# Conditioner and expert kernel: inputs laid out on the host instead of turned by TensorE, and setup work placed elsewhere

## The diff under test

The host hands over five more inputs: x by unit with its features on the partitions, fc1, fc2 and the per-sequence weights turned, and all per-partition biases in one array. The originals are still loaded where the router's fold and the final copy of x need them. TensorE no longer turns anything in the conditioner; ScalarE and VectorE make the high and low halves directly from the loaded tiles in SBUF. fc1 comes in four loads of 256 columns each, and the first layer of unit 0 waits for each in turn. The router's fold is placed at steps 5 and 6 of unit 0, and its bias part gets its operand from VectorE copies (before: four TensorE turns and a ScalarE copy). Two of the six portions of fc2 have their high half made by ScalarE, four by VectorE. GpSimd splits the first expert's W1 after the scatters of units 0 and 1, and W2 after those of 2 and 3 (before: both ahead of all scatters). The idle products at the start go from 24 to 40.

```diff
+        fc1t = wraw[0][:, 0, :].rearrange("p (k h) -> p k h", k=KD)
+        fc2t = wraw[0][:, 1, 0:C * SHARED].rearrange("p (c s) -> p c s", c=C)
+        expt = wraw[1][:, 1, (1 + B) * HID - C * D:].rearrange("p (b c s) -> p b c s", b=B, c=C)
...
@@ -255,27 +261,39 @@
         @block.sync
         def _(sp):
             def load_x(v):
-                wait_past(sp, tr_done, v)
-                sp.dma_start(xu[:, 0:J, 0:D],
-                             x_rows[bass.ds(v * UNIT, UNIT)].rearrange("(j p) d -> p j d", p=P)
-                             ).then_inc(x_landed, 16)
-
-            fc1_rows = fc1_w.rearrange("(c p) d -> p c d", p=P)
-            sp.dma_start(fc1raw[:, 0:C // 2, :], fc1_rows[:, 0:C // 2, :]).then_inc(fc1_landed[0], 16)
+                wait_past(sp, xlo_done, v)
+                sp.dma_start(xcols, x_turned[bass.ds(v, 1)].rearrange("a p j d -> p (a j) d")).then_inc(x_landed, 16)
+
+            def load_fc1(g):
+                at = slice(2 * g * P, (2 * g + 2) * P)
+                sp.dma_start(fc1t[:, :, at], fc1_turned[:, :, at]).then_inc(fc1_landed[g], 16)
+
+            load_fc1(0)
             load_x(0)
-            sp.dma_start(fc1raw[:, C // 2:C, :], fc1_rows[:, C // 2:C, :]).then_inc(fc1_landed[1], 16)
-
+            for g in range(1, C // 2):
+                load_fc1(g)
+            sp.dma_start(fc2t[:, :, :], fc2_turned[:, :, :]).then_inc(fc2t_landed, 16)
+            sp.wait_ge(tok_landed, 16)
+            which = [sp.value_load(tok_sb[0:1, b:b + 1], min_val=0, max_val=NCOND - 1) for b in range(B)]
+
+            def load_exp(b):
+                sp.dma_start(expt[:, b], exp_turned[bass.ds(which[b], 1)].rearrange("a p c s -> p (a c) s")
+                             ).then_inc(expt_landed[b], 16)
+
+            load_exp(0)
+            load_x(1)
+            for b in range(B):
+                sp.dma_start(cbx[SHARED - P:P, b:b + 1], exp_b[bass.ds(which[b], 1), :].rearrange("a q -> q a")
+                             ).then_inc(cbx_landed, 16)
+                sp.dma_start(cbias[:, b, SHARED:D],
+                             exp_b[bass.ds(which[b], 1), :].rearrange("a q -> (a q)").partition_broadcast(P)
+                             ).then_inc(bias_landed, 16)
             sp.dma_start(fc2raw[:, 0, :], fc2_w[0:P, :]).then_inc(fc2_landed[0], 16)
-            sp.wait_ge(tok_landed, 16)
             for b in range(B):
-                which = sp.value_load(tok_sb[0:1, b:b + 1], min_val=0, max_val=NCOND - 1)
                 sp.dma_start(fc2raw[0:SHARED - P, 1 + b, :], fc2_w[P:SHARED, :]).then_inc(fc2_landed[b], 16)
                 sp.dma_start(fc2raw[SHARED - P:P, 1 + b, :],
-                             exp_w[bass.ds(which, 1)].rearrange("a q h -> (a q) h")).then_inc(fc2_landed[b], 16)
-                sp.dma_start(cbias[:, b, SHARED:D],
-                             exp_b[bass.ds(which, 1), :].rearrange("a q -> (a q)").partition_broadcast(P)
-                             ).then_inc(bias_landed, 16)
-            load_x(1)
+                             exp_w[bass.ds(which[b], 1)].rearrange("a q h -> (a q) h")).then_inc(fc2_landed[b], 16)
+            load_exp(1)
...
-            sp.wait_ge(set_tr, 2 * KD)
+            sp.wait_ge(set_lo, C // 2)
             load_raw(0, 0)
-            sp.wait_ge(fc2_landed[1], 32)
-
             sp.dma_start(out[0:N], x_rows).then_inc(out_set, 16)
             sp.wait_ge(fill_ready, 2)
             sp.dma_start(out[N:N + WIDE].rearrange("(j p) d -> p j d", p=P), fill[:, :, 0:D]).then_inc(out_set, 16)
-
+            load_x(2)
             sp.dma_start(b2bc[:, :, :], b2.partition_broadcast(P)).then_inc(b2_landed, 16)
-            load_x(2)
-            load_raw(1, 0)
             load_x(3)
             sp.wait_ge(fold_mm, 7)
             load_raw(0, 1)
-            for v in range(4, 6):
-                load_x(v)
+            load_x(4)
+            sp.wait_ge(set_lo, C // 2 + 6)
+            load_raw(1, 0)
+            load_x(5)
             load_raw(1, 1)
...
-            split_first(0)
-            split_first(1)
-
             def scatter(v, q):
                 hold(slots_done, v + 1)
                 for k in range(2):
@@ -415,9 +431,13 @@
                         pool.indirect_dma_start(xs[:, :], bass.IndirectOffsetOnAxis(ap=idx[q][:, k, j:j + 1], axis=0),
                                                 xrow[q][:, j, :], None).then_inc(scattered[q], 16)
 
-            with pool.Fori(0, NV, 2) as v:
+            for v in range(0, NV, 2):
                 for q in range(2):
                     scatter(v + q, q)
+                if v == 0:
+                    split_first(0)
+                if v == 2:
+                    split_first(1)
...
+                if isinstance(v, int) and v == 0 and c % 2 == 0:
+                    pe.wait_ge(set_lo, c // 2 + 1)
...
             def fold_router(n, half):
 
-                pe.wait_ge(bias_ready, 2)
+                if half == 0:
+                    pe.wait_ge(fc2_landed[max(n - 1, 0)], 32 if n == 2 else 48)
+                if n == 0 and half == 0:
+                    pe.wait_ge(small_landed, 32)
                 for c in range(half * C // 2, (half + 1) * C // 2):
                     mm = nc.tensor.matmul(FOLD[:, (n * C + c) * E:(n * C + c + 1) * E], fc2raw[:, n, c * P:(c + 1) * P],
                                           wg_sb[:, min(n, 1), :], start=True, stop=True)
                 mm.then_inc(fold_mm, 1)
...
-                    if not back:
-                        if c == 3:
-                            pe.wait_ge(set_lo, 2 * KD)
-                        if 2 <= c < 2 + C // 2:
-                            turn_fc2(c - 2)
-                        if c == 3:
-                            turn_cbias()
-                        if 4 <= c < 6:
-                            fold_router(0, c - 4)
-                        if 6 <= c < 8:
-                            fold_router(1, c - 6)
-                        if c == 7:
-                            fold_bias()
+                    if not back and 5 <= c < 7:
+                        fold_router(c - 5, 0)
+                        fold_router(c - 5, 1)
+                    if not back and c == 7:
+                        fold_bias()
                     if c == LAG and not route and back:
-                        pe.wait_ge(set_lo, 2 * KD + C // 2)
+                        pe.wait_ge(set_lo, C // 2 + 4)
                         pe.wait_ge(fold_ready, 1)
-                    if not route and back and c in (2, 4):
-                        turn_fc2(C // 2 + c // 2 - 1)
                     if not route and back and 4 <= c < 6:
                         fold_router(2, c - 4)
-                    if c == 3 and not last:
-                        turn_x(v + 1)
...
             pe.wait_ge(const_ready, 1)
-            keep_clock(3)
-            pe.wait_ge(ident_ready, 1)
-            for h in range(2):
-                pe.wait_ge(fc1_landed[h], 16)
-                for k in range(KD):
-                    turn_setup([fc1raw[:, 4 * h + t, k * P:(k + 1) * P] for t in range(4)])
-                if h == 0:
-                    turn_x(0)
-
-            pe.wait_ge(small_landed, 64)
-            nc.tensor.transpose(rL[:, 0:C + E * C], brow[:, :], ident[0:C + E * C, 0:C + E * C]).then_inc(bias_tr, 1)
-            pe.wait_ge(set_lo, KD)
+            keep_clock(5)
             cond_body(0, 0, back=False, route=False)
             cond_body(1, 1, route=False)
...
-            act.dma_start(brow[0:C, :], fc1_b.rearrange("(c p) -> c p", p=P)).then_inc(small_landed, 16)
-            act.dma_start(brow[C:C + E * C, :], b1.rearrange("e (c p) -> (e c) p", p=P)).then_inc(small_landed, 16)
-            for k in range(KD):
-                act.dma_start(wg_sb[:, k, :], wg[k * P:(k + 1) * P, :]).then_inc(small_landed, 16)
+            act.dma_start(biasT[:, :], bias_turned[:, :]).then_inc(small_landed, 16)
+            act.dma_start(wg_sb[:, :, :], wg.rearrange("(k p) e -> p k e", p=P)).then_inc(small_landed, 16)
...
-            def hi_x(v, parity, n_rows=UNIT):
-                act.wait_ge(tr_done, v + 1)
+            def hi_x(v, parity):
+                act.wait_ge(x_landed, v * 16 + 16)
                 wait_past(act, s1_done, C * (v - 1))
-                dst = xT[:, parity if isinstance(parity, int) else bass.ds(parity, 1), 0]
-                if not isinstance(parity, int):
-                    dst = dst.rearrange("p o k t -> p (o k) t")
-                nc.scalar.activation(dst[:, :, 0:n_rows], xps[:, :, 0:n_rows], ACT.Copy).then_inc(xhi_done, 1)
+                nc.scalar.activation(xT[:, parity, 0, :, 0:UNIT], xcols, ACT.Copy).then_inc(xhi_done, 1)
...
+            def fc1_hi(g):
+                act.wait_ge(fc1_landed[g], 16)
+                at = slice(2 * g * P, (2 * g + 2) * P)
+                nc.scalar.activation(fc1T[:, 0, :, at], fc1t[:, :, at], ACT.Copy).then_inc(set_hi, 1)
+
+            def fc2_hi(n):
+                act.wait_ge(fc2t_landed, 16)
```

(160 more changed lines are left out.)

72 lines of the change are left out of this document (13 added, 59 removed).

## The program it belongs to

```python
# conditioner: the last 64 output columns use the weights chosen for each sequence
h = gelu(x @ fc1_w.T + fc1_b)                       # exact gelu
shared   = h @ fc2_w.T + fc2_b                      # 192 columns
expert_x = h @ experts_w[indices].T + experts_b[indices]   # 64 columns
xt = concatenate([shared, expert_x], axis=-1).reshape(B * L, D)
# mixture of experts
G, I = top_k(sigmoid(xt @ Wg), 2)
h = gelu(einsum('nd,edf->enf', xt, W1) + b1)        # tanh gelu
y = einsum('enf,efd->end', h, W2) + b2
out = x + sum over the 2 chosen experts of G * y
```

## The kernel as it stood

| what | before |
|---|---|
| median of 3 runs | 410.62 us (410.29 to 410.75) |
| profiled execution, own time | 412.24 us |
| span of the profile | 410.5 us |
| TensorE matmul busy | 365.1 us, 89% of the span |
| TensorE weight load busy | 358.2 us, 87% |
| ScalarE busy | 244.2 us, 59% |
| VectorE busy | 227.1 us, 55% |
| GpSimd busy | 119.6 us, 29% |
| mean granted TensorE clock | 0.964 of full |

### Profiler output for the unedited kernel

One profiled execution on the slowest core, in us unless ns is written; L12 is line 12 of the kernel. 1 busy time (PEld: TensorE's weight loads), 2 busy tenths in 40 slices (PEclk: granted clock), 3 DMA queues, 4 the chain that ended last, 5 costly groups with the idle time before them and its releaser, 6 DMA issues.

```text
span 410.5 us, 11422 instructions
## 1 busy us (share of the span) xinstructions
PE 365.1 (89%) x2995; PEld 358.2 (87%) x2996; DVE 227.1 (55%) x630; ACT 244.2 (59%) x524; POOL 119.6 (29%) x108
## 2 busy tenths in 40 slices
PE   6999989999997556699999699999999999999950
PEld 5999989999987556599999599999999999999940
DVE  3353776555656441766677765557645544666530
ACT  3645656666641053877779876678766666687500
POOL 2060542233335200041231542123432113305151
PEclk9979999999999995999999999999999999999985
DMA  7991405121112674672558583326732223303042
GB/s 224 317 358 46 125 28 169 65 79 54 55 41 94 185 215 133 206 202 60 135 147 226 139 211 59 60 32 174 167 60 54 56 37 54 65 0 38 0 53 26
DMA packets 33353, 45.66 MB, mean 111 GB/s; under 512 B 2762, under 2 KB 29714, under 8 KB 33170
## 3 DMA queue, kind: packets, MB, share of 16 engines
q1 hardware_dynamic: 25072, 35.28, 27.3%
q0 software_dynamic: 7584, 9.85, 15.1%
q10 hardware_dynamic: 674, 0.24, 0.4%
HBM read 31.87 MB, written 15.59 MB: 116 GB/s over the span
## 4 chain that ended last, share of the span: by engine, by line
PE 71%; DMA 8%; issue 6%; DVE 5%; SPq 2%; POOL 2%; ACT 2%; DVEq 1%; POOLq 1%; ACTq 1%
PE hps L634 22%; PE yps L642 20%; PE hps L460 11%; PE yps L471 11%; PE xps L480 3%; DMA out_rows<-ysb,yidx 3%; DMA raw<-in_L_cond_fc_w 2%; DMA raw<-in_L_ffn_W 2%; DMA expert_rows<-fill 1%; PE yps L499 1%; PE rL L526 1%; ACT g L871 1%; POOL out_rows L443 1%; POOL out_rows L428 1%; SPq L323 1%
## 5 line engine op out<-in xcount | busy, mean ns | idle before, releaser
L932 DVE TENSOR_TENSOR hT<-g,hT 128x256 fp32r<-128x256 f32 (+1 forms) x200 | 90.7, 457 | 109.7 <-ACT hT L874 73.8
L634 PE MATMUL hps<-xT,w1s 128*128 (+1 forms) x816 | 135.3, 301 | 16.4 <-issue 8.3
L634 PEld LDWEIGHTS hps<-xT,w1s 128*128 128x128 f32 x816 | 115.4, 190 | 20.6 <-issue 18.5
L642 PE MATMUL yps<-w2s,hT 128*128 (+1 forms) x888 | 127.6, 282 | 0.5 <-DVE hT L932 0.5
L428 POOL DMA_INDIRECT out_rows<-ysb,yidx x39 | 64.7, 1659 | 191.8 <-DVE yidx L1177 184.8
L642 PEld LDWEIGHTS yps<-w2s,hT 128*128 128x128 f32 x888 | 116.0, 189 | 0.7 <-DVE hT L932 0.7
L871 ACT ACTIVATE g<-hps,biasT 128x256 f32<-128x256 f32 (+1 forms) x136 | 68.4, 503 | 60.8 <-PE hps L634 58.2
L874 ACT ACTIVATE hT<-g 128x256 fp32r<-128x256 f32 (+1 forms) x136 | 61.1, 450 | 4.3
L460 PE MATMUL hps<-xT,fc1T 128*128 128x256 f32 x384 | 58.5, 294 | 0.0
L471 PE MATMUL yps<-fc2T,hT 128*128 (+1 forms) x384 | 57.3, 291 | 1.3 <-DVE rows L955 1.3
L460 PEld LDWEIGHTS hps<-xT,fc1T 128*128 128x128 f32 x384 | 52.8, 201 | 0.0
(11 more groups left out here) (135 smaller groups left out, 248.8 us busy)
## 6 DMA issues: line engine op xcount, KB each, us to landing
raw<-in_L_ffn_W SPq DMA_DIRECT2D x16, 1024.0 KB, 6.7
xu<-expert_rows SPq DMA_DIRECT2D x17, 397.5 KB, 3.3
expert_rows<-fill SPq DMA_DIRECT2D x8, 397.5 KB, 5.5
xu<-in_x SPq DMA_DIRECT2D x8, 256.0 KB, 2.8
raw<-in_L_cond_fc_w SPq DMA_DIRECT2D x3, 512.0 KB, 7.4
b2bc<-in_L_ffn_b SPq DMA_DIRECT2D x1, 1024.0 KB, 11.6
out_rows<-ysb,yidx POOLq DMA_INDIRECT x39
raw<-in_L_cond_fc_w SPq DMA_DIRECT2D x2, 256.0 KB, 7.4
```

Source lines behind the costliest of these rows:

```text
L634: mm = nc.tensor.matmul(hps[:, c % 2, 0:n_rows], w1s[:, a, k, c * P:(c + 1) * P], xT[:, bass.ds(v % 2, 1), b, k, 0:n_rows], start=(n == 0) ...
L642: mm = nc.tensor.matmul(yps[:, j, 0:D], hT[:, a, c, j * P:(j + 1) * P], w2s[:, bass.ds(slot, 1), b, c, :], start=(c == 0 and n == 0), stop ...
L932: nc.vector.tensor_tensor(hT[:, 1, c, 0:n_rows], g[:, c, 0:n_rows], hT[:, 0, c, 0:n_rows].bitcast(F32), ALU.subtract).then_inc(hsplit_done, 1)
```

## Measured

Run time went up by 2.5%.

The kernel became slower: 419.97 us median (419.42 to 420.94) against 410.69 us for the kernel before beside it, ratio 1.0254, 95% interval 1.0216 to 1.0291. The prediction of 401.0 us and its range are missed on the wrong side.

What follows compares the result with a forecast made beforehand. TensorE was taken to bound the conditioner. Gains of 3.5, about 3.5 and 3 us sum to 10; against perhaps 1 and about 1 us lost, with the clock possibly better, net about 9.5 us: 401.0 us, range 397.5 to 405.5.

Steps and rivals of the forecast that it cites:

- That TensorE bounds the conditioner, and that its change moves the end: Conditioner: waits run through TensorE's matmuls almost without a gap; work removed shortens the run, and the expert phase moves up equally.
- The earlier start: First layer of unit 0: first product starts near 8 us in place of 11.67, a gain of 3.5 us.
- The turns that leave units 0 and 1: Units 0 and 1: 24 of 40 setup turns and the bias turn leave TensorE, about 3.5 us; the folds stay.
- The late weights of the fold: Unit 0: folds wait for weights late in the queue; with fc1 halves asked of ScalarE and VectorE, perhaps 1 us lost.
- The clock: TensorE's granted clock of 0.50 between 28 and 32 us may fall elsewhere or be shorter; no size given.
- The net gain of 9.5 us: Whole kernel: gains of 10 us, less perhaps 1 and about 1, with a possible clock return, net about 9.5 us.
- GpSimd's splits: Router's VectorE steps, 1.29 us beside a split: disturbed units go from one to two, so about 1 us may go.
- The turn of x: Conditioner units: turn of x costs 0.44 us in each, seven times, so 3 us gained.
- The strongest way to the other side: Late fold weights stall unit 0 some 8 us, half clock doubles, 4 us more, router disturbed: 412 us; slower 0.03.

Runs made afterwards that it cites:

- the three placements: Kernel as changed with GpSimd's splits ahead of all scatters, second fold one step earlier, fold's loads ahead of fc2 turned: 410.5 us beside 410.17 us, no interval.
- the third group: Last of three groups of follow-up runs, each set against the kernel before on the same chip, which took 409.71 us median in this group.

## Looking back

### Why the prediction was wrong

**The main cause of the slowdown.** The router's fold, which TensorE does inside unit 0, had its weights loaded behind fc2 and the other new tiles. TensorE waited 4.2 us for them, and its granted clock, which fell near the end of that wait, was half (1.2 of 2.4 GHz) for 17.1 us, against 6.8 us in the kernel before. Unit 0 lasted 24.5 us in place of 15.05. With nothing changed but the order of the loads, the fold's weights ahead of fc2, the kernel took 412.46 us, 1.0083 times the kernel before (1.0053 to 1.0113), while the kernel as changed took 1.0254 times (1.0216 to 1.0291). That is 7.0 of the 10.4 us that the ratio makes of the loss (9.3 us by the medians). How the 7.0 us divide between the wait, the clock and the rest is not shown by times.

**That TensorE bounds the conditioner, and that its change moves the end.** Right. The conditioner ended 9.3 us later and the rest took 1.2 us less.

**The earlier start, 3.5 us.** Right: the first product came at 7.29 us in place of 11.41, 4.1 us earlier.

**The turns that leave units 0 and 1, 3.5 us.** The work did leave: in the chain of waits of the kernel before, six groups of turns and the turn of the bias take 3.4 us there. (The share of 24 in 40 turns that take 7.9 us, to which the prediction points, would be 4.7 us.) But these two units went from 32.6 to 42.4 us.

**The late weights of the fold, "perhaps 1 us".** This is the step that failed: the trace has a wait of 4.2 us. The rest of unit 0's extra length is mostly the pace of TensorE. From 20.6 us on 11.1 us ran at the half clock, which costs 5.6 us, against 0.3 us in the kernel before. And its first 36 products took 8.85 us, at the pace of the half clock, where the full pace of 0.71 us for six makes 4.3; in the kernel before only about the first 18 went so slowly (4.0 us in place of 2.1). An estimate from these rows: 4.2 of wait, 5.3 of half clock and 2.7 of slow start, less 2.7 for the turns that left unit 0, make 9.5 us; the unit became 9.4 us longer. Why the slow start lasted longer is open.

**The clock, said to "fall elsewhere or be shorter".** The direction was wrong. The net gain of 9.5 us needs 1.5 us from the clock, since 10 less 1 less 1 is 8, and no line of the prediction states them. The half clock became longer. What the traces support, and the times don't settle, is that the idle TensorE ahead of the fold did it. In four profiled executions TensorE waited 2.2 us or more for the fold's weights (4.2 us as changed, 4.8 us with the splits put back, 4.9 us with the second fold put back, 2.2 us with the three placements together), and the half clock that began there lasted 17.1 us in each. In three it waited 1.2 us or less (the loads reordered alone, and two kernels with the wait filled by idle products), and it lasted 10.2 us. The cleanest two differ only in 40 idle products put into a wait of 2.2 us: the fold began at 15.94 us and 16.03 us, and the conditioner ended at 123.4 us and 120.3 us. Their medians are 410.5 and 405.42 us, but the first is of four executions from 404.43 to 412.47 us, so the times don't prove it. Filling the wait in the kernel as changed gave no gain in the median (419.33 us against 419.97; ratios 1.0285 and 1.0254). The Trainium skill, page "TensorE: Matmul & The Clock Gate", section "What's actually happening", says that the throttled state is the default and that activity releases it; the trace agrees that idleness goes with the half clock, since 4.2 us of waiting ended in a clock of 0.51. But TensorE was then reported busy for 4.00 of 4.00 us in three stretches running at 0.50, so busy by the profile did not bring the clock back here.

**Whether the blocks of the fold do it.** The fold stands in two blocks of 16 products with 8 columns. In the kernel before, the same two blocks changed nothing (ratio 1.000, 0.9965 to 1.0035). With the three placements and the wait filled, the ratios were 0.9886 with the products spread over four steps and 0.9888 in blocks. What makes the remaining 10.2 us of half clock with blocks is open; the spread kernel had its half clock ahead of the fold instead, in the one execution that was profiled.

**GpSimd's splits, about 1 us.** The mechanism was right and the size was off. They cost 3.0 us by ratio when moved alone in the kernel before (414.26 us, ratio 1.0073, 1.0032 to 1.0114). With them put back in the kernel as changed the conditioner ended 5.8 us earlier in the trace and the kernel took 415.98 us, 1.0197 times the kernel before, where the intervals still overlap. The term was taken from a two-input step of the router; such steps took 1.27 to 1.36 us each beside a split. The one-input steps of 16 columns that the moved splits met took 5.67 us (two together) and 5.62 us (one), and ended with the whole of GpSimd's two-input part. The Trainium skill, page "GPSIMD Engine Reference", section "Specifications", names this: GpSimd shares its SBUF interfaces with VectorE, with contention for VectorE instructions that use two ports or have two SBUF inputs. The trace agrees for the steps with two inputs, 1.27 to 1.36 us in place of 0.28. That the steps with one input were held longer still is what the trace shows; whether they use two ports, no run here shows.

**The turn of x, 0.44 us a unit.** Right where nothing else acted: units 2 and 3 became 0.7 and 0.4 us shorter.

**What the prediction did not have.** The second sequence's fold came one step later, so that TensorE waited 1.9 us ahead of unit 2. With that step put back alone the wait was gone in the trace, and the time was 418.38 us, hardly less by ratio (1.0246, 1.0199 to 1.0293).

**The strongest way to the other side.** It named the late weights and the longer half clock and gave them 412 us and a chance of 3 in 100. That was the mechanism of the result; its chance was far too low. The load order in the diff puts fc2 turned (768 KB), the per-sequence weights turned (256 KB), the second x (256 KB) and four small loads ahead of the first load of the fold, so the wait could have been priced from the queue.

**The gain was there.** With the loads in the other order, the splits and the second fold put back, and the wait filled, the same host layouts gave 405.42 us, ratio 0.9888 (0.9845 to 0.9931): 1.1% faster, where 2.3% was forecast.

### What to carry to other kernels

When a layout moves to the host, the original may still be loaded for another user: add up the bytes and the issues that are queued ahead of each first use, and order the loads by the step that needs them. Price a wait of the engine that bounds the kernel at its length plus the half clock behind it, read from a stretch of the trace that has such a wait. GpSimd work with two inputs in SBUF belongs where VectorE has no short steps that others wait for; price it by the whole run of such instructions, not by one.

### What the runs showed of the hardware

- Beside GpSimd's four two-input instructions on 128x512 fp32 (1.26 us each), a VectorE step with two SBUF inputs on 128x128 took 1.27 to 1.36 us in place of 0.28, about the length of one of them, while a step with one input of 16 columns took 5.06 to 5.62 us in place of 0.16 to 0.17, about the length of all four. The smaller and simpler step was held longest. Two of these lines, from the timelines of the kernel before and of the kernel as changed:

```profile
48.23 1.36 DVE L968 TENSOR_TENSOR same<-z 128x128 f32<-128x128 f32 x1
```

```profile
108.23 5.62 DVE L949 TENSOR_SCALAR rows<-th 128x16 f32<-128x16 f32 x1
```

- The half clock can last far longer than the wait ahead of it: 17.1 us with waits of 4.2, 4.8, 4.9 and 2.2 us, 10.2 us with waits of 1.2, 0.3 and 0.2 us, with TensorE busy nearly all through by the profile.
- The clock column can read 1.00 while TensorE goes at half pace: ahead of the first fall in the trace, 36 products took 8.85 us where 4.3 us is the full pace. Check the column against the time of a known product.
- Executions of one kernel differ with it: the kernel before took 406.04 to 412.75 us in the third group, at mean clocks of 0.976 down to 0.952, so a change of this size needs ratios over several executions, and one trace of each kernel can mislead by 2 or 3 us.
